# Unit 2 of a recommendation tower: gathers unbroken, rows transposed first, far products between gathers, and the last MLP over two banks

## The chip, the cores and the metric

The kernel runs on one core of one Trainium2 chip. The metric is the device time of one execution in microseconds (us). The kernel before takes 340.53 us, the median of 3 runs (340.1 to 340.95).

## The reference, cut to what matters

For each of 512 samples, 32 embedding rows of 16 floats are gathered from 32 tables. Three layers of a compressed interaction network follow, and a small MLP on their sums:

```python
e = jnp.stack([tbl_0[ids[:, 0]], ..., tbl_31[ids[:, 31]]], axis=1)     # (512, 32, 16)
x0 = xk = e
outs = []
for W in (W0, W1, W2):                                                # W: (32, hk, 64)
    xk = relu(einsum('bmd,bhd,mhk->bkd', x0, xk, W))                  # (512, 64, 16)
    outs.append(sum(xk, axis=2))                                      # (512, 64)
h = concatenate(outs + [dense_ctx], axis=1)                           # 3*64 + 16 = 208
h = maximum(h @ W_top1 + b_top1, 0)                                   # 512 wide
h = maximum(h @ W_top2 + b_top2, 0)                                   # 256 wide
y = h @ W_top3
```

All of it is float32.

## The kernel before, in words

The samples are worked through in nine units: units 0 and 1 of 32 samples, units 2 to 8 of 64. Samples and the 16 embedding places together are the free axis, so a unit is 512 or 1024 columns wide, in two tiles. There is no scheduler: each of the five engines has its own program, written out in order, and they meet in semaphores. An instruction that waits holds up all that stands behind it on its engine.

The rows of a unit come to life in these steps:

1. POOL (GpSimd) issues indirect DMAs, `gather` (L359): 8 for a small unit, 16 for a large one, into `gath`. There are two such buffers, so the gathers of unit p wait until unit p-2 is transposed.
2. PE (TensorE) transposes them by matmuls with an identity, `transpose_x0` (L716), once the last of them has landed.
3. ACT (ScalarE) copies the result to `x0_t` (L487) and issues two DMAs that write it to a scratch tensor in HBM (L490, L492), all in `copy_x0`.
4. SP waits for these and reads the rows back in many shifted copies: `x0rep` (L281), the blocks `x0sh_own` (two buffers) and `x0sh_shared` (L293), and `x0far` (L288). A block also waits until PE has done with what stood in its place, a unit or two earlier (`p2_used`).

Each layer is products on DVE (VectorE), and for some chunks on POOL, which PE multiplies by the weights:

- layer 0 of unit p: two DVE products (L607) from `x0sh_own` and from a copy of `x0rep` that ACT put in PSUM (L499), and one product of `x0far` by POOL, `far_products` (L385; DVE for unit 0); PE sums them (L695, L746).
- layer 1: eight DVE products (L620) of all blocks with x1, into a ring of five places, and PE behind it (L695).
- layer 2: the blocks are multiplied in place by x2, by DVE (L631, L636) and, for chunks 8, 9 and for large units 2, 3, by POOL (L392) once ACT has made `x2_sb`; PE behind them (L695).

ACT spreads a layer's result over the partitions for the next one, `spread` (L435), and keeps a copy in `relu_z`, `keep_z` (L446). POOL adds the 16 embedding places of that copy up to z in three steps, `sum_z` (L368). Each block of 128 samples has its MLP: PE folds z (`fold_z01` L777, `fold_z2` L783), then `mlp_h1` (L798, L804), `mlp_h2` (L817) and `mlp_y` (L825), with ACT in between (L507, L512, L518, L525, L531). They are put between the groups of layer 2 of later units; the last block's stand alone at the program's end, with a few matmuls of the identity (`keep_busy`, L702) between them.

In the main loop over p, DVE does layer 1 of unit p, layer 0 of unit p+1, layer 2 of unit p. PE does the same, and within layer 2 of unit p it transposes unit p+2 ahead of a group n: `{0: 5, 1: 4}.get(p, 1)`. ACT does `layer1_done(p)`, `layer0_done(p + 1)`, `copy_x0(p + 2)`, then `layer2_done(p)`. POOL places the gathers among its products and sums by a small table, `before` and `after`.

## Time and profile before

| what | value |
|---|---|
| median of 3 runs | 340.53 us (340.1 to 340.95) |
| profiled execution, own time | 339.62 us |
| its span, first to last instruction | 337.8 us |
| PE busy | 303.2 us (90%) |
| DVE busy | 291.1 us (86%) |
| POOL busy | 233.9 us (69%) |
| ACT busy | 93.6 us (28%) |
| mean granted TensorE clock | 0.985 of full speed |

Times within the span are counted from its start. A busy engine is one with an instruction under way; a wait is shown with the instruction that ended it. PE's matmuls are two records each (float32), and their ends are modelled.

### The profile page before, as it was taken

To read this page: it belongs to the slowest core of one execution; us is meant where nothing else is said; L and a number is where in the kernel's file an instruction comes from. 1 tells how busy PE (TensorE), PEld (TensorE's weight loads), DVE (VectorE), ACT (ScalarE), POOL (GpSimd) and SP (SyncE) were. 2 spreads that over 40 slices of the span, in tenths; PEclk is the share of its full clock that TensorE was granted. 3 is DMA by queue.
4 is the path that set the end of the run, shared out by engine and by line. 5 is a ranking of instruction groups with operands and counts; after the bars stand their busy time and mean duration, and the time that the engine had idled before them with its cause. 6 is when DMAs were issued, how large, how long until landed. Compare 5 with 4: busy or idle time off the path is not lost.

```text
span 337.8 us, 4489 instructions
## 1 busy us (share of the span) xinstructions
PE 303.2 (90%) x1766; PEld 142.0 (42%) x1766; DVE 291.1 (86%) x169; ACT 93.6 (28%) x183; POOL 233.9 (69%) x246
## 2 busy tenths in 40 slices
PE   0296799499899989999999999999999999999996
PEld 0183466154223335443334356433343465433246
DVE  2017799599999999999999999999999999996950
ACT  1001241430155013702180117220730236006102
POOL 4777787787758887797789776978794207900940
PEclk9999879989999999999999999999999999999999
DMA  6569667987995995179907992779459913200000
GB/s 216 148 190 379 212 245 237 394 350 256 349 408 163 419 405 199 53 263 402 386 12 274 368 404 69 256 278 408 173 185 420 416 76 126 124 0 2 0 0 2
DMA packets 23791, 78.27 MB, mean 232 GB/s; under 512 B 11509, under 2 KB 16121, under 8 KB 18522
## 3 DMA queue, kind: packets, MB, share of 16 engines
q1 hardware_dynamic: 12466, 75.35, 57.7%
q10 hardware_dynamic: 7208, 1.58, 2.3%
q0 software_dynamic: 4096, 1.06, 2.3%
q8 instruction: 14, 0.23, 0.3%
q14 instruction: 7, 0.06, 0.0%
HBM read 76.40 MB, written 1.57 MB: 231 GB/s over the span
## 4 chain that ended last, share of the span: by engine, by line
PE 42%; POOL 23%; issue 11%; DVE 11%; DMA 10%; ACT 2%; SPq 1%; ACTq 0%; DVEq 0%; POOLq 0%
PE acc L695 31%; POOL gath L359 20%; DMA gath<-table,rows_sb 5%; DVE ring L620 4%; DVE x0sh_own L636 3%; PE x_ps L695 3%; DMA x0far<-x_scratch 3%; DVE x0sh_shared L636 3%; PE aux L817 2%; POOL relu_z L368 2%; DMA x_scratch<-x_t 2%; ACT x_ps L435 1%; PE aux L716 1%; DVE x0sh_shared L631 1%; POOL x0sh_own L392 1%
## 5 line engine op out<-in xcount | busy, mean ns | idle before, releaser
L695 PE MATMUL acc<-ring,w_sb 128*64 128x512 f32 (+1 forms) x720 | 150.1, 564 | 12.4 <-DVE ring L607 9.2
L359 POOL DMA_INDIRECT gath<-table,rows_sb x128 | 121.8, 951 | 39.4 <-issue 33.0
L620 DVE TENSOR_TENSOR ring<-x0sh_own,x_ps 128x2048 f32<-128x2048 f32 (+1 forms) x54 | 106.6, 2044 | 0.0
L392 POOL TENSOR_TENSOR x0sh_own<-x0sh_own,x_sb 128x1024 f32<-128x1024 f32 (+1 forms) x34 | 75.5, 2255 | 35.1 <-ACT x_sb L435 35.1
L695 PEld LDWEIGHTS acc<-ring,w_sb 128*64 128x64 f32 x720 | 60.4, 142 | 93.7 <-issue 61.9
L695 PE MATMUL acc<-x0sh_own,w_sb 128*64 128x512 f32 (+1 forms) x384 | 75.8, 542 | 0.3 <-DVE x0sh_own L636 0.3
L636 DVE TENSOR_TENSOR x0sh_own<-x0sh_own,x_ps 128x2048 f32<-128x2048 f32 (+1 forms) x36 | 68.1, 1955 | 0.0
L435 ACT ACTIVATE x_ps<-acc 64x512 f32<-64x512 f32 (+1 forms) x70 | 36.9, 527 | 79.8 <-PE acc L695 61.8
L607 DVE TENSOR_TENSOR ring<-x0sh_own,aux 128x2048 f32<-128x2048 f32 (+1 forms) x18 | 36.3, 2046 | 23.6 <-DMA x0sh_own<-x_scratch 18.3
L695 PEld LDWEIGHTS acc<-x0sh_own,w_sb 128*64 128x64 f32 x384 | 27.1, 137 | 41.9 <-issue 34.2
L620 DVE TENSOR_TENSOR ring<-x0sh_shared,x_ps 128x2048 f32<-128x2048 f32 (+1 forms) x18 | 36.0, 2044 | 0.0
L368 POOL TENSOR_TENSOR relu_z<-relu_z 128x128 f32<-128x128 f32 (+2 forms) x48 | 26.2, 545 | 7.8 <-ACT relu_z L446 5.7
L695 PE MATMUL acc<-x0sh_shared,w_sb 128*64 128x512 f32 (+1 forms) x128 | 26.8, 540 | 0.0
L446 ACT ACTIVATE relu_z<-acc 128x512 f32<-128x512 f32 (+1 forms) x26 | 14.3, 548 | 40.2 <-PE acc L695 39.6
L636 DVE TENSOR_TENSOR x0sh_shared<-x0sh_shared,x_ps 128x2048 f32<-128x2048 f32 (+1 forms) x11 | 20.7, 1894 | 2.8 <-ACT x_ps L435 2.8
L716 PE MATMUL aux<-ident,gath 128*64 128x128 f32 x64 | 5.8, 291 | 17.4 <-DMA gath<-table,rows_sb 17.4
L435 ACT ACTIVATE x_sb<-relu_z 64x512 f32<-64x512 f32 (+1 forms) x36 | 20.9, 581 | 1.3
L631 DVE TENSOR_TENSOR x0sh_shared<-x0sh_shared,x_ps 128x1024 f32<-128x1024 f32 (+1 forms) x16 | 16.7, 1083 | 1.1 <-ACT x_ps L435 1.1
L499 ACT ACTIVATE aux<-x0rep 128x512 f32<-128x512 f32 x16 | 9.0, 593 | 23.8 <-DMA x0rep<-x_scratch 23.6
L695 PEld LDWEIGHTS acc<-x0sh_shared,w_sb 128*64 128x64 f32 x128 | 10.0, 137 | 7.4 <-issue 5.1
L716 PEld LDWEIGHTS aux<-ident,gath 128*64 128x64 f32 x64 | 4.0, 140 | 21.6 <-issue 15.3
L695 PE MATMUL x_ps<-x0sh_own,w_sb 128*64 128x512 f32 x48 | 10.7, 596 | 0.3 <-DVE x0sh_own L636 0.3
(53 smaller groups left out, 125.2 us busy)
## 6 DMA issues: line engine op xcount, KB each, us to landing
x0sh_own<-x_scratch SPq DMA_DIRECT2D x14, 2048.0 KB, 16.0
x0sh_own<-x_scratch SPq DMA_DIRECT2D x18, 1024.0 KB, 7.3
x0sh_shared<-x_scratch SPq DMA_DIRECT2D x7, 2048.0 KB, 7.8
x0rep<-x_scratch SPq DMA_DIRECT2D x7, 512.0 KB, 3.7
gath<-table,rows_sb POOLq DMA_INDIRECT x128
x0sh_own<-x_scratch SPq DMA_DIRECT2D x4, 512.0 KB, 5.2
x0sh_shared<-x_scratch SPq DMA_DIRECT2D x2, 1024.0 KB, 8.8
w_sb<-w SPq DMA_DIRECT2D x2, 512.0 KB, 5.8
```

The source lines that it names most:

```text
L359: pool.indirect_dma_start(out=gath[p % 2][:, D * jj:D * jj + D], out_offset=None, in_=table, in_offset=bass.IndirectOffsetOnAxis(ap=rows_s ...
L368: nc.gpsimd.tensor_tensor(out, a, b, ALU.add).then_inc(then, 1)
L392: nc.gpsimd.tensor_tensor(chunk, chunk, x2_sb[:, 0:width(p)], ALU.mult).then_inc(p2_pool, 1)
L435: last = nc.scalar.activation(x[64 * half:64 * half + 64, step * t:step * t + n], src[64 * t:64 * t + 64, 0:n], ACT.Relu)
L446: nc.scalar.activation(relu_z[l][:, 0:n], src[:, 0:n], ACT.Relu).then_inc(acc_read, 1)
L499: last = nc.scalar.activation(aux[:, TILE * t:TILE * t + TILE], x0rep[:, TILE * t:TILE * t + TILE], ACT.Copy)
L607: nc.vector.tensor_tensor(ring_slot(p, turn), x0_chunks(p, GC * n, GC), over(aux, p, GC), ALU.mult).then_inc(ring_ready, 1)
L620: nc.vector.tensor_tensor(by_tile(ring_slot(p, turn), p), by_tile(x0_chunks(p, GC * g, GC), p), over_tiles(x1_ps, p, GC), ALU.mult).then_i ...
L631: nc.vector.tensor_tensor(half, half, x2_half, ALU.mult).then_inc(p2_dve, 1)
L636: nc.vector.tensor_tensor(chunk, chunk, over_tiles(x2_ps, p, n), ALU.mult).then_inc(p2_dve, 1)
L695: last = nc.tensor.matmul(to[64 * t:64 * t + 64, 0:n], w, prod[:, n * t:n * t + n], start=start, stop=stop)
L716: last = nc.tensor.matmul(x0_ps(p)[64 * t:64 * t + 64, P * jh:P * jh + P], gath[p % 2][:, P * jh + 64 * t:P * jh + 64 * t + 64], ident[:], ...
```

## The change

POOL: all 16 gathers of unit 2 are issued without a break; the sum z of layer 0, unit 0, which stood after the first eight, comes after unit 1's far products. `far_products(2)` stands ahead of the last four gathers of unit 3 and no longer behind them. The sum z of layer 2, unit 2, comes after four gathers of unit 5 and no longer after seven. PE: the rows of unit 2 are transposed ahead of group 0 of layer 2 of unit 0, and no longer ahead of group 5. ACT: their copy and its two DMAs stand ahead of `layer0_done(1)`, and no longer behind it. At the end: `fold_z01` of the last block is ahead of the last group of layer 2; the first half of its `mlp_h1` is ahead of the fold of z2; its h1 lies over two PSUM banks, and ACT and PE take it in two halves; the second half of its h2 is made by DVE, in a bank of its own; three in place of seven `keep_busy` matmuls.

```diff
+        def h1_ps(i, c):
+            at = TILE * (c // 2) + P * (c % 2) if i == NB - 1 else P * c
+            return (x2_ps if i == NB - 1 else aux)[:, at:at + P]
+        def h2_ps(i, n):
+            at = 0 if i == NB - 1 and n == 1 else TILE + P * n
+            return aux[:, at:at + P]
...
-                before, after = {0: ((2, 2, 2, 2), 4), 1: ((4, 8, 0, 0), 4)}.get(p, ((3, 3, 3, 3), 4))
+                before, after = {0: ((8, 0, 0, 0), 4), 1: ((4, 8, 0, 0), 4)}.get(p, ((3, 3, 3, 3), 4))
...
-                if p == 0:
-                    sum_z(0, 0)
+                if p == 3:
+                    sum_z(2, 2)
                 gather(before[0])
...
-                if 1 <= p < NU - 1:
+                if 1 <= p < NU - 1 and p != 3:
                     sum_z(p - 1, 2)
-                gather(before[1])
+                if p == 1:
+                    gather(before[1] // 2)
+                    far_products(2)
+                gather(before[1] - before[1] // 2 if p == 1 else before[1])
...
                 if p == 0:
                     far_products(1)
+                    sum_z(0, 0)
...
+            def finish_last_h1():
+                for half in range(2):
+                    act.wait_ge(h1_mm, NB + half)
+                    if half == 0:
+                        act.wait_ge(h2_mm, NB - 1)
+                    nc.scalar.activation(h1[:, 2 * half:2 * half + 2, :],
+                                         x2_ps[:, TILE * half:TILE * half + 2 * P].rearrange("p (c n) -> p c n", n=P),
+                                         ACT.Relu).then_inc(h1_ready, 1)
...
                 layer1_done(p)
+                if p == 0:
+                    copy_x0(2)
                 if p + 1 < NU:
                     layer0_done(p + 1)
-                if p + 2 < NU:
+                if p and p + 2 < NU:
                     copy_x0(p + 2)
...
-            sum_z(NU - 2, 2, 0)
-            sum_z(NU - 1, 1, 1)
+            sum_z(NU - 1, 1, 0)
+            sum_z(NU - 2, 2, 1)
+            dve.wait_ge(h2_mm, NB)
+            nc.vector.tensor_scalar(h2[:, 1, :], h2_ps(NB - 1, 1), bt2_sb[:, 1:2], 0.0, ALU.add, ALU.max).then_inc(h2_last, 1)
...
-                    if p + 2 < NU and n == {0: 5, 1: 4}.get(p, 1):
+                    if p + 2 < NU and n == {0: 0, 1: 4}.get(p, 1):
                         transpose_x0(p + 2)
...
+                    if p == NU - 1 and n == NG - 1:
+                        fold_z01(NB - 1)
                     layer2_group(p, n)
-            fold_z01(NB - 1)
-            keep_busy(4, bank(NU - 1, 1))
-            fold_last_z2()
             pe.wait_ge(mlp_in_ready, 2 * NB - 1)
             mlp_h1_01(NB - 1)
+            fold_last_z2()
+            keep_busy(2, bank(NU - 1, 1))
             pe.wait_ge(mlp_in_ready, 2 * NB)
             mlp_h1_2d(NB - 1)
-            keep_busy(3, bank(NU - 1, 1))
+            keep_busy(1, bank(NU - 1, 1))
             mlp_h2(NB - 1)
             mlp_y(NB - 1)
```

The order on POOL from the start, in the kernel before: `gath` is a gather's target (24 are units 0 and 1 and the first half of unit 2), `relu_z` and `z` are a sum, `x0sh_own` is POOL's part of layer 2 of unit 0.

```order
6 L359 DMA gath<-table,rows_sb 128x16 x24
7 L368 ISA
8 L368 TENSOR_TENSOR relu_z<-relu_z 128x128
9 L368 TENSOR_TENSOR relu_z<-relu_z 128x64
10 L368 TENSOR_TENSOR z_0<-relu_z 128x32
11 L359 DMA gath<-table,rows_sb 128x16 x8
12 L385 TENSOR_TENSOR x0far<-x0far 128x64
13 L392 TENSOR_TENSOR x0sh_own<-x0sh_own,x_sb 128x512 x2
```

The same place in the changed kernel, whose lines lie a little further down the file:

```order
6 L366 DMA gath<-table,rows_sb 128x16 x32
7 L392 ISA
8 L392 TENSOR_TENSOR x0far<-x0far 128x64
9 L375 TENSOR_TENSOR relu_z<-relu_z 128x128
10 L375 TENSOR_TENSOR relu_z<-relu_z 128x64
11 L375 TENSOR_TENSOR z_0<-relu_z 128x32
12 L399 TENSOR_TENSOR x0sh_own<-x0sh_own,x_sb 128x512 x2
```

The sum of three adds moved from the middle of unit 2's gathers to behind unit 1's far products.

ACT at the same time, before: `x_ps` is a spread of x1 or x2, `relu_z` what `keep_z` writes, `x_t` the copy of a unit's transposed rows and `x_scratch` its two DMAs.

```order
14 L435 ACTIVATE x_sb<-relu_z 64x256 x4
15 L435 ACTIVATE x_ps<-acc 64x256 x4
16 L446 ACTIVATE relu_z<-acc 128x256
17 L487 ACTIVATE x_t<-aux 128x256
18 L490 DMA x_scratch<-x_t 128x4x64
19 L492 DMA x_scratch<-x_t 128x2x64
20 L446 ACTIVATE relu_z<-acc 128x256
```

And in the changed kernel:

```order
14 L446 ACTIVATE x_sb<-relu_z 64x256 x4
15 L498 ACTIVATE x_t<-aux 128x256
16 L501 DMA x_scratch<-x_t 128x4x64
17 L503 DMA x_scratch<-x_t 128x2x64
18 L446 ACTIVATE x_ps<-acc 64x256 x4
19 L457 ACTIVATE relu_z<-acc 128x256 x2
```

The copy of unit 2's rows and its two DMAs moved ahead of the spread of unit 1's x1 and the copy for unit 1's z, which POOL's next sum reads.

PE at the program's end, in the changed kernel, from the next to last groups of layer 2 on (`x_ps<-x0sh_own`):

```order
88 L721 MATMUL x_ps<-x0sh_own,w_sb 64x512 x12
89 L803 MATMUL aux<-z_1,fold_sb 64x128 x2
90 L721 MATMUL x_ps<-x0sh_own,w_sb 64x512 x4
91 L824 MATMUL x_ps<-mlp_in,wt_sb 128x128 x4
92 L815 MATMUL aux<-z_1,fold_sb 64x64
93 L818 MATMUL aux<-relu_z,fold_sb 64x64 x8
94 L728 MATMUL acc<-ident 128x128 x2
95 L830 MATMUL x_ps<-mlp_in_2d,wt_sb 128x128 x4
96 L728 MATMUL acc<-ident 128x128
97 L847 MATMUL aux<-h,wt_sb 128x128 x8
98 L857 MATMUL aux<-h,wt_sb 1x128 x2
```

Before, rows 89 and 90 stood the other way round, row 91 stood behind row 93, and four and three identity matmuls stood where two and one stand now.

## Rows read from the trace of the kernel before

**Rows 1.** The page, part 1: busy time, share of the span, instructions.

```profile
PE 303.2 (90%) x1766; PEld 142.0 (42%) x1766; DVE 291.1 (86%) x169; ACT 93.6 (28%) x183; POOL 233.9 (69%) x246
```

**Rows 2.** Timeline of DVE: start, duration, line and operation [idle before, releaser].

```profile
51.72 6.87 DVE L620 TENSOR_TENSOR ring<-x0sh_own,x_ps 128x1024 f32<-128x1024 f32 x6
...
63.93 2.29 DVE L607 TENSOR_TENSOR ring<-x0sh_own,aux 128x2048 f32<-128x2048 f32 x1 [3.08 <-issue]
67.00 2.29 DVE L607 TENSOR_TENSOR ring<-x0sh_own,aux 128x2048 f32<-128x2048 f32 x1 [0.79 <-DMA x0sh_own<-x_scratch]
...
99.17 2.35 DVE L631 TENSOR_TENSOR x0sh_shared<-x0sh_shared,x_ps 128x1024 f32<-128x1024 f32 x2
```

**Rows 3.** Timeline of PE: units 0 to 3, one place of unit 7.

```profile
46.53 1.91 PE L695 MATMUL acc<-x0sh_shared,w_sb 128*64 128x256 f32 x16
50.85 0.62 PE L716 MATMUL aux<-ident,gath 128*64 128x128 f32 x8
...
66.36 5.35 PE L695 MATMUL acc<-ring,w_sb 128*64 128x512 f32 x16 [4.37 <-DVE ring L607]
...
76.69 0.66 PE L716 MATMUL aux<-ident,gath 128*64 128x128 f32 x8 [0.65 <-DMA gath<-table,rows_sb]
...
94.91 1.94 PE L695 MATMUL acc<-ring,w_sb 128*64 128x512 f32 x8 [0.26 <-DVE ring L620]
...
120.58 3.60 PE L695 MATMUL acc<-ring,w_sb 128*64 128x512 f32 x16
125.59 0.32 PE L783 MATMUL aux<-z,fold_sb 128*64 128x128 f32 x1 [1.41 <-POOL z L368]
...
138.90 0.61 PE L716 MATMUL aux<-ident,gath 128*64 128x128 f32 x8
...
245.80 0.66 PE L716 MATMUL aux<-ident,gath 128*64 128x128 f32 x8 [0.49 <-DMA gath<-table,rows_sb]
```

**Rows 4.** Timeline of POOL: gathers, far products, its part of layer 2.

```profile
32.69 0.94 POOL L359 DMA_INDIRECT gath<-table,rows_sb  x1 [0.30 <-issue]
...
43.84 0.94 POOL L359 DMA_INDIRECT gath<-table,rows_sb  x1 [0.30 <-issue]
...
50.08 0.98 POOL L359 DMA_INDIRECT gath<-table,rows_sb  x1
...
70.91 0.48 POOL L385 TENSOR_TENSOR x0far<-x0far 128x128 f32<-128x128 f32 x1
...
102.59 9.37 POOL L392 TENSOR_TENSOR x0sh_own<-x0sh_own,x_sb 128x1024 f32<-128x1024 f32 x4 [3.36 <-ACT x_sb L435]
```

**Rows 5.** The chain that ended last: a gather from issue to landing.

```profile
69.96 6.69 DMA gath<-table,rows_sb
...
172.16 2.28 DMA gath<-table,rows_sb
```

**Rows 6.** Timeline of ACT, units 0 to 2.

```profile
46.80 1.46 ACT L435 ACTIVATE x_ps<-acc 64x256 f32<-64x256 f32 x4 [2.83 <-PE acc L695]
...
51.50 0.38 ACT L487 ACTIVATE x_t<-aux 128x256 f32<-128x256 f32 x1 [2.84 <-PE aux L716]
...
52.32 1.15 ACTq L492 DMA_DIRECT2D x_scratch<-x_t  x1
```

**Rows 7.** Stretch of 1 us, PE alone: PE busy, PEclk, DMA share, GB/s.

```profile
67.00:68.00 1.00, 1.00 (x5) 0.50 0.99 400
```

**Rows 8.** Timeline of the end, PE and ACT.

```profile
329.86 1.16 PE L798 MATMUL x_ps<-mlp_in,wt_sb 128*128 128x128 f32 x8
330.85 1.06 PE L804 MATMUL x_ps<-mlp_in_2d,wt_sb 81*128 81x128 f32 x8
332.60 2.05 PE L817 MATMUL aux<-h,wt_sb 128*128 128x128 f32 x16
...
331.95 0.60 ACT L518 ACTIVATE h<-x_ps 128x512 f32<-128x512 f32 x1 [1.71 <-PE x_ps L804]
334.69 0.62 ACT L525 ACTIVATE h<-aux,bt_sb 128x128 f32<-128x128 f32 x2 [2.14 <-PE aux L817]
```

More of the change, by code:

```diff
@@ L166, in build @@
         h2_ready = sem("h2_ready")
+        h2_last = sem("h2_last")
         y_mm = sem("y_mm")
@@ L173, in z2_ps @@
             return aux[0:K, TILE:TILE + P] if i == NB - 1 else aux[0:K, P:2 * P]
-        def h1_ps(i):
-            return x2_ps[:, 0:TILE] if i == NB - 1 else aux[:, 0:TILE]
+        def h1_ps(i, c):
[4 more added lines that the diff above has]
+            return aux[:, at:at + P]
         def x0_ps(u):
@@ L415, in _ @@
                     pool.wait_ge(ring_ready, layer1_turn(p, 6) + 1)
-                if 1 <= p < NU - 1:
+                if 2 <= p < NU - 1:
                     far_products(p + 1)
@@ L517, in finish_h1 @@
                     act.wait_ge(h2_mm, i)
-                nc.scalar.activation(h1[:], h1_ps(i).rearrange("p (c n) -> p c n", n=P), ACT.Relu).then_inc(h1_ready, 1)
+                nc.scalar.activation(h1[:], aux[:, 0:TILE].rearrange("p (c n) -> p c n", n=P), ACT.Relu).then_inc(h1_ready, 1)
+            def finish_last_h1():
[6 more added lines that the diff above has]
+                                         ACT.Relu).then_inc(h1_ready, 1)
             def finish_h2(i):
@@ L523, in finish_h2 @@
                     act.wait_ge(y_mm, i)
-                for c in range(C2):
-                    last = nc.scalar.activation(h2[:, c, :], aux[:, TILE + P * c:TILE + P * c + P], ACT.Relu,
-                                                bias=bt2_sb[:, c:c + 1])
+                for c in range(1 if i == NB - 1 else C2):
+                    last = nc.scalar.activation(h2[:, c, :], h2_ps(i, c), ACT.Relu, bias=bt2_sb[:, c:c + 1])
                 last.then_inc(h2_ready, 1)
@@ L570, in _ @@
                     finish_y(i - 1)
+                if p == NU - 1:
+                    copy_z01(NB - 1)
                 layer2_done(p)
-            copy_z01(NB - 1)
             copy_z2(NB - 1)
-            finish_h1(NB - 1)
+            finish_last_h1()
             finish_h2(NB - 1)
@@ L646, in sum_z @@
                 dve.wait_ge(acc_read, unit(p, l) + 1)
+                if l == 1:
+                    dve.wait_ge(x2_sb_ready, p + 1)
                 nc.vector.tensor_tensor(r[:, 0:4 * s], r[:, 0:4 * s], r[:, 4 * s:8 * s], ALU.add).then_inc(z_last, 1)
@@ L797, in mlp_h1_01 @@
                 for c in range(C1):
-                    nc.tensor.matmul(h1_ps(i)[:, P * c:P * c + P], wt1_sb[:, 0, P * c:P * c + P], mlp_in_01[:],
-                                     start=(c == 0), stop=False, skip_group_check=True)
+                    nc.tensor.matmul(h1_ps(i, c), wt1_sb[:, 0, P * c:P * c + P], mlp_in_01[:],
+                                     start=(c == 0 or i == NB - 1 and c == 2), stop=False, skip_group_check=True)
             def mlp_h1_2d(i):
@@ L803, in mlp_h1_2d @@
                 for c in range(C1):
-                    last = nc.tensor.matmul(h1_ps(i)[:, P * c:P * c + P], wt1_sb[0:rows, 1, P * c:P * c + P],
+                    last = nc.tensor.matmul(h1_ps(i, c), wt1_sb[0:rows, 1, P * c:P * c + P],
                                             mlp_in_2d[0:rows, i, :], start=False, stop=True, skip_group_check=True)
+                    if i == NB - 1 and c == 1:
+                        last.then_inc(h1_mm, 1)
                 last.then_inc(h1_mm, 1)
@@ L815, in mlp_h2 @@
                 for c in range(C1):
+                    if i == NB - 1 and c == 2:
+                        pe.wait_ge(h1_ready, NB + 1)
                     for n in range(C2):
-                        last = nc.tensor.matmul(aux[:, TILE + P * n:TILE + P * n + P], wt2_sb[:, c, P * n:P * n + P],
-                                                h1[:, c, :], start=(c == 0 and n == 0), stop=(c == C1 - 1),
+                        last = nc.tensor.matmul(h2_ps(i, n), wt2_sb[:, c, P * n:P * n + P],
+                                                h1[:, c, :], start=(c == 0 and (n == 0 or i == NB - 1)), stop=(c == C1 - 1),
                                                 skip_group_check=True)
@@ L824, in mlp_y @@
                 for c in range(C2):
+                    if i == NB - 1 and c == 1:
+                        pe.wait_ge(h2_last, 1)
                     last = nc.tensor.matmul(y_ps, wt3_sb[:, c:c + 1], h2[:, c, :], start=(c == 0), stop=(c == C2 - 1))
```

## The prediction

> **What bounds the kernel now.** I read the page first: PE is busy for 90% of the span [rows 1], so the end moves only by time that PE stands still or works slowly. Then the timelines. DVE's shows two waits for the blocks of unit 2, 3.08 and 0.79 us [rows 2], its last ones for data. PE's shows waits for gathers ahead of the transposes (0.65 in unit 3, 0.49 in unit 8), one of 1.41 for POOL's z of unit 2, and a wait of 4.37 for DVE in the same stretch as DVE's [rows 3]. The chain of waits shows why gathers matter: one of them takes 2.28 us from issue to landing in a quiet stretch and 6.69 in a stretch where the DMA engines are full [rows 5, 7]. So four engines hand each other unit 2 and unit 3: POOL gathers, PE transposes, ACT copies, SP loads. After that PE and DVE have little room, and the end is a serial MLP.
>
> **The change part by part.**
>
> Gathers of unit 2. The last would have followed a gather at 32.69 by eight pitches of 1.25 (0.94 and 0.30 idle), at 42.7; the sum in between put it at 43.84 [rows 4]. Gain 1.1. Landing: 2.28 to 6.69 later [rows 5], 45.0 to 49.4; nothing shows it here, since PE comes late enough not to wait at 50.85 [rows 3]. I take 47.4, between the two, as unit 1's loads are just ending then.
>
> Transposes first. PE is free for them at 46.53 [rows 3], waits to 47.4 and needs 0.66, so they end at 48.1. The same work goes away at 50.85; layer 2 of unit 0 starts 1.5 late (bounds: 0.5 late if the rows are there, 3.5 at 49.4).
>
> ACT. Copy and two DMA issues now run ahead of unit 1's x1. From copy to second issue it is 0.82, and that issue takes 1.15 [rows 6]: the spread starts at about 50.2 in place of 46.80 and ends, 1.46 later, at 51.7. DVE asks for x1 at 51.72 [rows 2]. I cost it at nothing, and the cover is just used up: each later us of landing is one us of DVE.
>
> Queued behind that spread is ACT's copy for z of unit 1 (spread of 1.46 and copy together end 1.9 after the spread's start, so now at 52.1), and behind this POOL's sum, 1.3 with the gap to the first gather of unit 3. These gathers start at 53.4 in place of 50.08 [rows 4]: 3.3 late (2.7 if the second issue takes half as long).
>
> Loads of unit 2. ACT's copy is at 48.1 in place of 51.50, 3.4 early. Blocks also wait for PE's groups of layer 2 of unit 0, which come 1 late less the transposes ahead of them; I take 2.3 early for DVE, of the 3.87 that its two waits hold (bounds 0 and 3.87).
>
> Far products of unit 2. POOL did them at 70.91 behind 16 gathers [rows 4]; now behind 12, at 70.91 + 3.3 - 4 x 1.25 = 69.2. PE's layer 0 of unit 2, which needs them, is then not held. But their 0.48 and a short gap of 0.2 stand ahead of the last four gathers.
>
> Gathers of unit 3. Last issue: 69.96 + 3.3 + 0.7 = 73.9. Landing 76.2 to 80.6 by the two rows. The DMA share is 0.99 [rows 7], and unit 2's loads, then its shared block, fill the engines until about 80. I take 79.9, nearer to 6.69, because 69.96 is this very gather. Before, it landed at 76.65.
>
> PE at these transposes. It came there at 76.04 (76.69 less the wait) [rows 3]; with far products and blocks about 1.9 earlier it comes at 74.1 and waits 5.8. What follows then runs slowly: after the wait of 4.37, 16 records took 5.35 at a granted clock of 0.50, the 1.2 GHz level, where 16 others take 3.60 [rows 3, 7]. Price 1.7.
>
> From transposes to the end of unit 2's layer 1 PE took 76.69 to 96.85 (94.91 + 1.94), 20.2, in part at DVE's pace; unhindered the last four groups of layer 2 (3.5, small) and eight of layer 1 at 1.75 each (16 records 3.60, less overlap) are 14.0, with the transposes 17.7. New end: 79.9 + 17.7 + 1.7 = 99.3, 2.4 late.
>
> What is late next. DVE's layer 2 of unit 2 needs ACT's first half of x2, 1.2 after that: 100.5 in place of 99.17 [rows 2], 1.3 late; its gain of 2.3 is gone. POOL's layer 2 waited 3.36 for ACT's `x2_sb` at 102.59 [rows 4]; 2.4 late. The 9.37 of products, two sums and 16 gathers of unit 5 follow on POOL without a gap that could take it up. Unit 5 landed just before PE asked for it at 138.90 without a wait [rows 3]; with 0.5 of room, PE is 1.9 late there.
>
> z of unit 2 after four gathers: PE's 1.41 goes away. It counts nothing in the sum, since PE then waits for unit 5; up to 1.4 if unit 5 is not late.
>
> The rest. Waits for gathers such as 0.49 at unit 8 [rows 3] take up part of a delay: 1.9 becomes about 1.4 at the end (bounds 0.9 and 1.9).
>
> The end. `mlp_h1_01` (1.16) leaves the chain, as it fills the place of four identity matmuls: `mlp_h1_2d` starts at 330.4 in place of 330.85, after the two that are left, 0.4 early. ACT's relu of 0.60 came between its end and `mlp_h2` at 332.60 [rows 8]; with halves, the first starts half a us earlier and the second runs beside PE: 0.6. The two activations of 0.62 become one on ACT beside one on DVE: 0.3. Sum 1.3. DVE's one from PSUM isn't shown in this shape; between 0 and 0.6 it loses or gains at most 0.3. Handing over halves adds two waits; bounds of the end 0.5 and 1.6.
>
> **Sum.** Against the profiled execution, 339.62 (span 337.8 and 1.82 around it): 339.62 + 1.4 - 1.3 = 339.7. It stood 0.91 under the median, so 340.6 on the scale of 340.53.
>
> **Rivals.**
>
> Quick landing: unit 3's gathers take 2.28, as in the quiet stretch. For it: unit 2's loads run earlier, so the last gathers may meet free engines; against it: 6.69 for this gather, under a load that is the same. They land at 76.2; PE waits 2.1, and a slow stretch, if one follows, falls where DVE sets the pace. DVE keeps its 2.3. POOL is free for layer 2 of unit 2 about 1.0 early (unit 4's gathers start some 2.8 late but save the wait for far data, and POOL had 3.36 of room), unit 5 lands 1.0 early, and PE, without the 1.41, follows: 1.0 gained. With the end, 2.3: 338.2. The Trainium skill (DMA: Bandwidth & Descriptors, Anatomy of one DMA — SWDGE (gpsimd) path) gives an indirect DMA a fixed 2.0 us and bytes over 436 GB/s, which for 8 KB is 2.02 whatever else runs; by that rule this rival is the forecast. The trace agrees with it at 2.28 and not at 6.69.
>
> Slower: the rows of unit 2 land at 49.4 (2 later). Place: PE's new wait at 46.53. All that stood on the edge moves by 2: x1 of unit 1 is 1.9 late for DVE, unit 3's gathers start 5.3 late, PE's unit 2 ends 4.4 late, unit 5 as much; at the end 3.0. With the end of the program, 1.7 slower: 342.2. It decides from a landing of 48.7 on, where the loss passes the 1.3 of the end by 1.0. For it: unit 1's loads run until about 48; against it: the gathers are issued 1.1 earlier than those that were in place at 50.85.
>
> The end gives little: it is a chain of short steps, and only 0.5 comes. Then 341.4, within the bound below.
>
> **How the numbers follow.** A measurement of this kernel can tell 0.3%, about 1.0 us, from no change. Forecast 340.6: 0.43, with the range 339.5 to 341.5. Quick landing 338.2: 0.33. Slower 342.2: 0.19. The end gives little: 0.05. Most of quick landing and some of the forecast's lower edge are faster: 0.36; slower 0.21 with a little of the forecast's upper edge; the rest, 0.43, no change. The range of 8 in 10 goes from just over quick landing's time with some of its cases beyond, 338.2, to 342.0, short of the slower case's worst.
>
> **What would show it.** Timeline of PE: transposes of unit 2 at 47 to 48 with a wait under 1.5; those of unit 3 near 80 after a wait of 5 to 6, then a stretch of granted clock 0.50 (near 76 without one: quick landing). Timeline of POOL: unit 3's first gather at 53, not 50. DVE: the waits 3.08 and 0.79 nearly gone, layer 2 of unit 2 at 100 to 101. PE: no wait at the fold of z2 of unit 2, a new one at unit 5's transposes. The end: from the last group of layer 2 to the last activation 1.3 shorter. The prediction is wrong if POOL's gathers of unit 3 start at 50 to 51, or if PE's delay of unit 3 is taken up before unit 5.

## The result and the profile after

The changed kernel took 342.62 us (median of 20 runs, 339.87 to 344.76) against 340.5 of the kernel before, run beside it. The ratio is 1.0072, with an interval of 1.0049 to 1.0095: slower by 0.7%, some 2.4 us. A second measurement gave 343.17 us and 1.0098 (1.0060 to 1.0136). The forecast was 340.6, no change, with a range up to 342.0. Single runs of one kernel spread by about 1% to either side, so medians decide here, and a trace shows one execution only. Medians are of all runs; ratios and their intervals leave out the runs over 1.5% above the fastest of their kernel.

Two executions of the changed kernel were traced: the first took 342.32 us, the second 341.79. The busy times of the page, to set beside [rows 1]: PE 1.8 us more, its weight loads (PEld, which overlap PE) 5.2 more, the others within 0.8.

```profile
PE 305.0 (90%) x1758; PEld 147.2 (43%) x1758; DVE 291.9 (86%) x170; ACT 93.8 (28%) x183; POOL 233.3 (69%) x246
```

PE's timeline in the first trace, from the transposes of unit 2 to those of unit 5, answers to [rows 3]; start, duration, line, operation, and in brackets the idle time before it and its releaser:

```profile
48.75 1.12 PE L742 MATMUL aux<-ident,gath 128*64 128x128 f32 x8 [1.51 <-issue]
...
71.28 1.27 PE L772 MATMUL acc<-x0far,w_sb 128*64 128x128 f32 x16 [2.56 <-POOL x0far L392]
...
77.73 0.66 PE L742 MATMUL aux<-ident,gath 128*64 128x128 f32 x8 [0.22 <-DMA gath<-table,rows_sb]
...
107.32 1.12 PE L742 MATMUL aux<-ident,gath 128*64 128x128 f32 x8 [4.32 <-DMA gath<-table,rows_sb]
108.23 3.63 PE L721 MATMUL acc<-x0sh_shared,w_sb 128*64 128x512 f32 x8
...
122.64 3.60 PE L721 MATMUL acc<-ring,w_sb 128*64 128x512 f32 x16
...
129.72 0.27 PE L809 MATMUL aux<-z,fold_sb 128*64 128x128 f32 x1
...
142.67 0.65 PE L742 MATMUL aux<-ident,gath 128*64 128x128 f32 x7
```

The same transposes of unit 4 in the kernel before, which [rows 3] does not show:

```profile
104.42 0.66 PE L716 MATMUL aux<-ident,gath 128*64 128x128 f32 x8 [0.59 <-DMA gath<-table,rows_sb]
```

At unit 3 PE is 1.0 late (77.73 against 76.69). The loss stands at unit 4: a wait of 4.32 for its rows in place of 0.59, which makes PE 2.9 late, and then a stretch at half the clock: eight records take 3.63 that took 1.89 elsewhere. From the transposes to the row at 122.64 it is 15.3 (12.5 in the kernel before), and PE is 5.7 late. The z of unit 2 is in time (129.72 has no wait; 1.41 before), which gives some of it back. PE reaches unit 5's transposes at 142.67 in place of 138.90 [rows 3], 3.8 late, without a wait there.

Why the rows of unit 4 are late is seen on POOL, whose timeline in the same trace answers to [rows 4]:

```profile
47.75 0.85 POOL L375 TENSOR_TENSOR relu_z<-relu_z 128x128 f32<-128x128 f32 x2
...
53.64 0.85 POOL L375 TENSOR_TENSOR relu_z<-relu_z 128x128 f32<-128x128 f32 x2 [4.71 <-ACT relu_z L457]
...
54.97 0.98 POOL L366 DMA_INDIRECT gath<-table,rows_sb  x1
```

The sum at 53.64 waits for the Relu of ACT's line 457. ACT's timeline, to [rows 6] (ACTq is its queue of DMA issues):

```profile
49.91 0.38 ACT L498 ACTIVATE x_t<-aux 128x256 f32<-128x256 f32 x1 [6.57 <-PE aux L742]
50.32 0.37 ACTq L501 DMA_DIRECT2D x_scratch<-x_t  x1
50.72 0.85 ACTq L503 DMA_DIRECT2D x_scratch<-x_t  x1
51.70 1.46 ACT L446 ACTIVATE x_ps<-acc 64x256 f32<-64x256 f32 x4 [1.40 <-issue]
53.18 0.38 ACT L457 ACTIVATE relu_z<-acc 128x256 f32<-128x256 f32 x1
```

PE waits until 48.75 for the rows of unit 2 (its own row gives no releaser; with the same order in the first kernel under "The clock" below, the gather ended this wait, 5.17 after its issue). ACT copies them at 49.91, issues two DMAs, does unit 1's spread, and only at 53.18 the Relu of unit 1 for which POOL has stood idle 4.71. So unit 3's first gather starts at 54.97 in place of 50.08: 4.9 late. POOL issues gathers back to back from there on, and unit 4's last one is still 3.5 late (101.76 against 98.28). POOL's layer 2 of unit 2, which had waited 3.36 [rows 4], then starts where it did (102.72 against 102.59).

DVE, to [rows 2], got what the change was to give it, and gained nothing by it: no wait at the two products that had waited 3.08 and 0.79, yet layer 2 of unit 2 starts 0.84 early only, and the lead is lost at unit 4.

```profile
53.19 6.87 DVE L642 TENSOR_TENSOR ring<-x0sh_own,x_ps 128x1024 f32<-128x1024 f32 x6 [0.70 <-ACT x_ps L446]
...
62.25 4.48 DVE L629 TENSOR_TENSOR ring<-x0sh_own,aux 128x2048 f32<-128x2048 f32 x2
...
98.33 2.35 DVE L653 TENSOR_TENSOR x0sh_shared<-x0sh_shared,x_ps 128x1024 f32<-128x1024 f32 x2
```

The end, PE's row first and ACT's last, in the kernel before (two rows that are not in [rows 8]):

```profile
327.58 1.16 PE L702 MATMUL acc<-ident 128*128 128x128 f32 x8
...
336.00 0.27 ACT L531 ACTIVATE y_sb<-aux 1x128 f32<-1x128 f32 x1 [0.69 <-PE aux L825]
```

The same stretch of the changed kernel, from `mlp_h1_01`, which now follows layer 2's last group, to the last activation:

```profile
331.68 1.16 PE L824 MATMUL x_ps<-mlp_in,wt_sb 128*128 128x128 f32 x8
...
334.51 1.06 PE L830 MATMUL x_ps<-mlp_in_2d,wt_sb 81*128 81x128 f32 x8
...
338.74 0.27 ACT L550 ACTIVATE y_sb<-aux 1x128 f32<-1x128 f32 x1 [0.69 <-PE aux L857]
```

From the point where PE has done both layer 2's last group and `fold_z01` to the last activation it was 8.42 and is 7.06: 1.36 gained. So 4.1 late before the end (331.68 against 327.58), less 1.36, is 2.7, which is the difference of the spans (340.5 against 337.8).

The second trace loses the same in another place:

```profile
48.20 0.66 PE L742 MATMUL aux<-ident,gath 128*64 128x128 f32 x8 [1.99 <-issue]
...
80.88 1.12 PE L742 MATMUL aux<-ident,gath 128*64 128x128 f32 x8 [5.95 <-DMA gath<-table,rows_sb]
81.79 5.01 PE L721 MATMUL acc<-x0sh_own,w_sb 128*64 128x256 f32 x32
...
106.66 0.66 PE L742 MATMUL aux<-ident,gath 128*64 128x128 f32 x8
...
143.09 0.66 PE L742 MATMUL aux<-ident,gath 128*64 128x128 f32 x8 [1.38 <-DMA gath<-table,rows_sb]
```

Here unit 3's rows bring the wait, 5.95 with a slow stretch behind it, and unit 4's bring none. Unit 5's transposes are again 4.2 late. The first trace alone would have named unit 4 as the place; what the two have in common is POOL, where unit 3's first gather starts at 54.06 and 54.97. The chain of waits of the second trace has the gather itself: its issue, and the time until its rows have arrived (its landing).

```profile
74.27 6.56 DMA gath<-table,rows_sb
...
139.74 3.31 DMA gath<-table,rows_sb
...
247.05 2.28 DMA gath<-table,rows_sb
```

### The profile page after: what moved, and what is told of

The parts are those of the page before. It is cut to its first block, busy times and chain, and to the rows that moved or that the text cites. A ratio compares the mean times of both kernels' runs of the same rounds, so it can differ in the third digit from the quotient of the medians.

```text
span 340.5 us, 4474 instructions
## 1 busy us (share of the span) xinstructions
PE 305.0 (90%) x1758; PEld 147.2 (43%) x1758; DVE 291.9 (86%) x170; ACT 93.8 (28%) x183; POOL 233.3 (69%) x246
## 4 chain that ended last, share of the span: by engine, by line
PE 37%; POOL 22%; DVE 15%; issue 13%; DMA 9%; ACT 3%; ACTq 0%; SPq 0%; DVEq 0%; POOLq 0%
PE acc L721 27%; POOL gath L366 19%; DVE x0sh_own L658 5%; DVE ring L642 5%; DMA gath<-table,rows_sb 5%; PE x_ps L721 3%; DVE x0sh_shared L658 3%; PE aux L847 2%; ACT x_ps L446 2%; POOL relu_z L375 2%; DMA x0sh_own<-x_scratch 2%; DMA x_scratch<-x_t 2%; PE aux L742 1%; DVE x0sh_shared L653 1%; POOL x0sh_own L399 1%
## 5 line engine op out<-in xcount | busy, mean ns | idle before, releaser
L721 PE MATMUL acc<-ring,w_sb 128*64 128x512 f32 (+1 forms) x720 | 145.6, 555 | 6.7 <-DVE ring L629 5.3
L721 PEld LDWEIGHTS acc<-ring,w_sb 128*64 128x64 f32 x720 | 61.8, 139 | 82.1 <-issue 58.8
L446 ACT ACTIVATE x_ps<-acc 64x512 f32<-64x512 f32 (+1 forms) x70 | 36.9, 527 | 72.8 <-PE acc L721 49.8
L721 PE MATMUL acc<-x0sh_shared,w_sb 128*64 128x512 f32 (+1 forms) x128 | 31.4, 616 | 0.0
L742 PE MATMUL aux<-ident,gath 128*64 128x128 f32 x64 | 6.9, 329 | 23.2 <-DMA gath<-table,rows_sb 21.7
L742 PEld LDWEIGHTS aux<-ident,gath 128*64 128x64 f32 x64 | 4.8, 161 | 27.2 <-issue 17.1
L721 PEld LDWEIGHTS acc<-x0sh_shared,w_sb 128*64 128x64 f32 x128 | 12.4, 163 | 8.8 <-issue 6.2
L772 PE MATMUL acc<-x0far,w_sb 128*64 128x128 f32 (+1 forms) x144 | 9.7, 275 | 2.6 <-POOL x0far L392 2.6
```

Source lines behind the costliest of these rows:

```text
L446: last = nc.scalar.activation(x[64 * half:64 * half + 64, step * t:step * t + n], src[64 * t:64 * t + 64, 0:n], ACT.Relu)
L721: last = nc.tensor.matmul(to[64 * t:64 * t + 64, 0:n], w, prod[:, n * t:n * t + n], start=start, stop=stop)
L742: last = nc.tensor.matmul(x0_ps(p)[64 * t:64 * t + 64, P * jh:P * jh + P], gath[p % 2][:, P * jh + 64 * t:P * jh + 64 * t + 64], ident[:], ...
L772: done = nc.tensor.matmul(to[64 * t:64 * t + 64, f * c:f * c + f], w0_sb[:, N0 + FG // 2 * t + c, :], x0far[:, 0, 0:f], start=False, stop= ...
```

## Experiments

The theory is that of the **gathers' chain**: unit 2's rows first on PE and ACT makes POOL wait for unit 1's Relu, unit 3's and unit 4's gathers start late, and PE waits for rows of unit 3 or 4. The rivals: PE's own order at units 0 to 2 (held layer 2, slow stretches, far products), and an end that loses. Each kernel starts from the changed one, but for those that are, or build on, the end's edits alone.

**The end alone** (the kernel before with the diff's hunks on the last MLP and the order of DVE's two last sums).

```diff
-            fold_z01(NB - 1)
-            keep_busy(4, bank(NU - 1, 1))
-            fold_last_z2()
...
+            mlp_h1_01(NB - 1)
+            fold_last_z2()
+            keep_busy(2, bank(NU - 1, 1))
```

> The kernel before with the edits at the program's end alone. In the changed kernel the last group of layer 2 ends 4.1 us later than before and the last activation 2.74 later, so the end gives back 1.36. All theories that put the loss into units 0 to 4: 1.2 to 1.5 us faster than before, units 0 to 8 as before. A theory in which the end's edits lose (a DVE activation or two more waits that do not show): no gain, or slower than before.

Measured: 338.61, ratio 0.9946 (0.9923 to 0.9969). Once more at the end of the study:

> The kernel before with the end's edits alone, a second time, beside the repaired kernel: 337.8 to 339.3 us, ratio to the kernel before 0.993 to 0.997. All theories agree here.

338.89, ratio 0.9958 (0.9924 to 0.9991). So the end's edits gain 1.2 to 1.6, and the middle of the change costs about 4. The rival of a losing end falls.

**Unit 3's first gathers ahead of the sum that waits.**

```diff
                 sum_z(p, 1)
+                if p == 0:
+                    gather(after)
                 sum_z(p + 1, 0)
-                gather(after)
+                if p:
+                    gather(after)
```

> The changed kernel, in which POOL issues the first four gathers of unit 3 ahead of its sum z of layer 0 of unit 1, which waited 4.71 us for ACT. Theory of the gathers' chain (that wait makes the gathers of units 3 and 4 late, PE stands 4.3 us at unit 4's transposes and then runs slowly): unit 3's first gather at 49 to 50 and not 54.97, unit 4's last one 1 to 3 us earlier than 101.76, PE's wait at unit 4's transposes under 2.5, and 2 to 4 us faster than the changed kernel, so 0 to 1.5 faster than before. Rival, PE itself (the slow stretches at 44.8 to 51.6 and 72.1 to 75.5 and the 2.56 wait for far products set the end): less than 0.5 us gained.

Measured: 337.41, ratio 0.9924 (0.9897 to 0.9951), about 5 us under the changed kernel, of which nothing else was undone; 2 to 4 were foretold. In what follows it is called the repaired kernel. POOL in its trace:

```profile
47.47 0.85 POOL L375 TENSOR_TENSOR relu_z<-relu_z 128x128 f32<-128x128 f32 x2
48.40 0.25 POOL L375 TENSOR_TENSOR z<-relu_z 128x32 f32<-128x32 f32 x1
48.80 0.98 POOL L366 DMA_INDIRECT gath<-table,rows_sb  x1
...
53.55 0.87 POOL L375 TENSOR_TENSOR relu_z<-relu_z 128x128 f32<-128x128 f32 x2
```

The four gathers fill the time of the wait, and at 53.55 the Relu (done at 52.8) is there. PE still waits, for rows that land while it has nothing else, but it leaves both places early:

```profile
76.37 1.12 PE L745 MATMUL aux<-ident,gath 128*64 128x128 f32 x8 [4.05 <-DMA gath<-table,rows_sb]
...
103.00 0.66 PE L745 MATMUL aux<-ident,gath 128*64 128x128 f32 x8 [1.30 <-DMA gath<-table,rows_sb]
...
137.87 0.66 PE L745 MATMUL aux<-ident,gath 128*64 128x128 f32 x8 [1.00 <-DMA gath<-table,rows_sb]
```

A wait of 4.05 here and one of 4.32 in the changed kernel read alike; what counts is when the wait ends, for units 4 and 5 1.4 and 1.0 ahead of the kernel before (104.42, and 138.90 of [rows 3]) in the one, 2.9 and 3.8 behind it in the other. A second measurement:

> The changed kernel with unit 3's first four gathers ahead of the sum, a second time: 336.5 to 338.5 us, ratio to the kernel before 0.989 to 0.995. Theory of the gathers' chain: 1 us or so under the end's edits alone, which run beside it. If the first measurement was luck: level with them or above.

337.54, ratio 0.9934 (0.9901 to 0.9967). This is a version that beats both kernels. Over both measurements (24 and 23 runs) it lies 1.1 us under the end's edits alone by the means (interval 0.4 to 1.7).

**ACT's copy back behind unit 1's layer 0**, PE's transposes still first.

```diff
-                if p == 0:
-                    copy_x0(2)
                 if p + 1 < NU:
                     layer0_done(p + 1)
-                if p and p + 2 < NU:
+                if p + 2 < NU:
                     copy_x0(p + 2)
```

> The changed kernel, with ACT's copy of unit 2's rows back behind the spread of unit 1's x1; PE still transposes unit 2 first. Theory of the gathers' chain: ACT's z copy of unit 1 no longer waits for the gathers of unit 2, POOL's wait of 4.71 goes, unit 3's first gather at 50 to 51; 2 to 4 us faster than the changed kernel. Rival, PE itself: PE's wait of 1.5 for unit 2's rows and the slow stretch after it remain, so less than 0.5 us gained.

Measured: 338.51, ratio 0.9942 (0.9917 to 0.9968). ACT's order alone takes 4 us away: it is by ACT that the cost comes. Its traced execution (341.69) was 3 us above its median, so little is read from it: POOL's wait for that Relu is gone, but its layer 2 of unit 0 is late by other waits, unit 3's first gather stands at 52.81, and unit 3's rows are late.

**PE's transposes back too** (at the sixth group of layer 2 of unit 0).

```diff
-                    if p + 2 < NU and n == {0: 0, 1: 4}.get(p, 1):
+                    if p + 2 < NU and n == {0: 5, 1: 4}.get(p, 1):
```

> The changed kernel with both parts of unit 2's rows put back behind layer 2 of unit 0: TensorE's transposes at its sixth group, ScalarE's spread behind unit 1's layer 0. What is left of the middle is the unbroken gathers, the far products and the two sums. Against it stands the kernel with ScalarE's part alone put back (338.5 us). Theory of the gathers' chain: ScalarE's order is what matters, because it holds the Relu on which GpSimd's sum waits; TensorE's place of the transposes is worth under 1 us here, so 337.5 to 339.5 us, and unit 3's first gather starts at 50 to 52 us. Rival: the transposes' place decides by itself (wait for unit 2's landing with layer 2 of unit 0 held), and putting it back gains another 1.5 to 3 us: 335.5 to 337 us.

Measured: 339.04, ratio 0.9968 (0.9933 to 1.0002): level with the one before. With ACT's copy back, PE's place of the transposes costs nothing that shows. The rival of PE's order falls as the cause of the 4 us; the early transposes without the early copy gain nothing either.

**The unbroken gathers alone**, on the end's edits:

```diff
-                before, after = {0: ((2, 2, 2, 2), 4), 1: ((4, 8, 0, 0), 4)}.get(p, ((3, 3, 3, 3), 4))
+                before, after = {0: ((8, 0, 0, 0), 4), 1: ((4, 8, 0, 0), 4)}.get(p, ((3, 3, 3, 3), 4))
...
-                if p == 0:
-                    sum_z(0, 0)
...
                 if p == 0:
                     far_products(1)
+                    sum_z(0, 0)
```

> The kernel before with the end's edits and the unbroken gathers of unit 2 (sum of unit 0 behind them) alone. The last gather ends 1.1 us earlier and nothing asks for it early, since TensorE's transposes stay at the sixth group. Theory of the gathers' chain: GpSimd's order behind it costs the same time, unit 3's first gather stands at 50, so 338 to 339 us, no difference from the end's edits alone. Rival: an unbroken run of gathers, or the sum of unit 0 behind them, costs by itself (the z of unit 0 later, DMA engines busier): 339.5 us or more.

338.52, ratio 0.9952 (0.9922 to 0.9982): level with the end's edits alone, as expected.

**The early far products alone**, on the end's edits:

```diff
+                if p == 1:
+                    gather(before[1] // 2)
+                    far_products(2)
-                gather(before[1])
+                gather(before[1] - before[1] // 2 if p == 1 else before[1])
...
-                if 1 <= p < NU - 1:
+                if 2 <= p < NU - 1:
                     far_products(p + 1)
```

> The kernel before with the end's edits and unit 2's far products between unit 3's gathers alone. The four last gathers of unit 3 come 0.6 us later, the far products about 5 us earlier. Put back in the other kernel they cost 2.6 us. Theory of the gathers' chain, with TensorE at the far products no later than VectorE lets it: in the kernel before TensorE came to them at 71 and waited nothing, so 338 to 339 us, no difference. Rival: they hold back what follows on GpSimd (layer 2 of unit 1) and in that way VectorE, and early ones gain also here: 336 to 337.5 us.

339.34, ratio 0.9957 (0.9925 to 0.9988): again level with the end's edits alone. **And put back** in the repaired kernel (the same diff the other way):

> Unit 3's first four gathers ahead of the sum, as in the kernel of 337.4 us, and unit 2's far products put back behind all of unit 3's gathers. Those products then start at about 71 instead of 65.7 us, and TensorE wants them at 67.8, so it waits about 3.5 us there; but behind it it waited 4.05 for unit 3's rows in that kernel, so if the rows bound, nothing is lost: 337 to 338 us (theory of the gathers' chain, which counts only the landing, and even gains the 0.6 that the last four gathers come earlier). Rival, that the early far products are what repaid: the wait of 3.5 is added to the time, less what the rows' wait gives back, 338.5 to 340.5 us.

340.04, ratio 0.9959 (0.9916 to 1.0003), runs from 336.05 to 342.75. The median speaks for the rival, that early far products help once rows come early. But four of its 12 runs lie over 341.4, the other eight have a median of 338.2, and the interval overlaps that of the repaired kernel. Open.

**z of unit 2 back** behind three gathers, in the repaired kernel:

```diff
-                if p == 3:
-                    sum_z(2, 2)
                 gather(before[0])
...
-                if 1 <= p < NU - 1 and p != 3:
+                if 1 <= p < NU - 1:
```

> Unit 3's first four gathers ahead of the sum, and the sum of layer 2 of unit 2 put back behind the first three gathers of that stage. In the kernel of 337.4 us the early sum did not wait on GpSimd (118.9 us), and TensorE did not wait for z at 122.6. Put back, the sum comes 1.7 to 3.3 us later and TensorE waits 0.7 to 1.4 us for z again, as in the kernel before. If that wait is on the path: 338 to 339 us. If VectorE, which is nearly full there, sets the pace (the prediction counted this wait at nothing): 337.4 again, within 0.5.

> The fastest so far (336.62, unit 3's first four gathers ahead of the sum, the sum of layer 2 of unit 2 back behind three gathers) a second time, for its interval and a trace that is like its median. All theories: 336.3 to 337.5 us, ratio to the kernel before 0.988 to 0.993. In the trace unit 3's rows make TensorE wait up to 4 us, unit 4's under 2.4, and z of unit 2 is late by 0.7 to 1.4 without cost.

336.62 in 7 runs (0.9900, 0.9863 to 0.9938), then 339.42 in 12 (0.9984, 0.9953 to 1.0014). The two disagree by more than their intervals, so whether PE's wait for that z is on the path is not settled.

**The lateness made by itself.** The end's edits alone, with POOL held ahead of unit 3's first gather:

```diff
                 sum_z(p + 1, 0)
+                if p == 0:
+                    pool.wait_ge(ident_in, 16)
+                    for j in range(9):
+                        add(spare[:], ident[:], ident[:], spare_step)
+                        pool.wait_ge(spare_step, j + 1)
                 gather(after)
```

> The kernel before with the end's edits alone (338.6 us), plus some 4.9 us of GpSimd additions on a spare tile ahead of unit 3's first gather, which does what the wait of 4.71 did in the changed kernel, with nothing else of the middle changed. The additions read the identity and change no result. Theory of the gathers' chain: unit 3's first gather at 54 to 55 us, unit 4's at 80 to 82, TensorE waits 3 to 6 us in all for the rows of units 3 and 4, and the time is 341 to 343 us, nearly all of what the middle of the change costs. Rival, TensorE's own order at units 0 to 2 (held layer 2, wait for unit 2's rows and far products): this kernel has none of it, so its time stays within 1 us of 338.6.

344.88, ratio 1.0147 (1.0115 to 1.0179): 6.1 above the end alone, more than foretold. The first gather stands at 54.86, but far products are late as well, and PE shows both:

```profile
76.17 1.09 PE L773 MATMUL acc<-x0far,w_sb 128*64 128x128 f32 x16 [4.30 <-POOL x0far L394]
...
110.03 0.66 PE L743 MATMUL aux<-ident,gath 128*64 128x128 f32 x8 [3.67 <-DMA gath<-table,rows_sb]
```

So once more with the far products early:

> The kernel before with the end's edits, the early far products of unit 2, and 4.2 us of GpSimd additions on a spare tile ahead of unit 3's first gather. The additions change no result. Against it stands the same without additions (339.3 us). Theory of the gathers' chain: unit 3's first gather at 54 to 55 us, no wait over 1.5 us for far products, waits of 3 to 6 us for the rows of unit 3 or 4, 342 to 344 us. Rival, that the 344.9 of the kernel with additions and late far products was the wait for far products: 339 to 340.5 us here.

346.78, ratio 1.0149 (1.0086 to 1.0212), in 6 runs from 342.8 to 347.38; 342 to 344 was foretold. The wait for far products is down to 1.40, and the added time has not gone with it:

```profile
72.29 1.09 PE L776 MATMUL acc<-x0far,w_sb 128*64 128x128 f32 x16 [1.40 <-POOL x0far L394]
83.23 1.12 PE L746 MATMUL aux<-ident,gath 128*64 128x128 f32 x8 [6.39 <-DMA gath<-table,rows_sb]
...
132.74 0.32 PE L813 MATMUL aux<-z,fold_sb 128*64 128x128 f32 x1 [3.05 <-POOL z L377]
```

Nothing of the change's order on PE and ACT is in this kernel. POOL held by 4.2 (unit 3's first gather stands at 55.96, 5.9 later than in the kernel before) costs more than the whole middle of the change; this kernel also pays 3.05 for z, which the changed kernel's moved sum avoids.

**The changed kernel a second time**, whose trace is shown above:

> The changed kernel itself, a second time, as the scale for the others on this chip and for a second trace. Both theories: ratio to the kernel before 1.005 to 1.009 (342 to 343.5 us). Theory of the gathers' chain: GpSimd waits again over 3 us for ScalarE's Relu of unit 1 (line 457) ahead of unit 3's first gather, that gather starts 4 to 5 us later than in the kernel before (50.1), unit 4's first gather 3 to 4 us later than 77.5, and TensorE waits 3 to 5 us for unit 4's rows near 103 to 107 us. Rival, TensorE itself: the extra time stands in slow stretches and in the wait for unit 2's far products ahead of 77 us, and unit 4's wait is small in this second trace.

The chain's first part came as foretold (POOL's wait 3.99, unit 3's first gather 4.0 late). Unit 4's wait of 3 to 5 did not: it stood at unit 3.

**The clock.** Multiplications of the identity ahead of the wait for unit 4's rows (`p == 4`), then for those of units 3 and 4:

```diff
-                pe.wait_ge(gathered[p % 2], gathered_until(p))
...
+                if p in (3, 4):
+                    keep_busy(16, x0_ps(p))
+                pe.wait_ge(gathered[p % 2], gathered_until(p))
```

> The changed kernel, with 16 matmuls of the identity by itself (0.27 us each, 4.4 in all) on PE ahead of its wait for the gathers of unit 4, into the place that the transposes then write; they are the only difference. Theory that half of the loss is the slow stretch after that wait (granted clock 0.50 from 106.2 to 113.0; layer 2 of unit 2 took 2.8 us more): the clock stays at 1.0 there and the kernel is 2 to 3 us faster than the changed one, about as fast as before. Rival, the gathers' lateness alone sets the end, and PE's slowness falls where it waits anyway: less than 0.7 gained.

> The changed kernel with 16 multiplications of the identity ahead of the waits for the rows of unit 3 and of unit 4, in place of idle time; they change no result. The rows land no earlier. If the slow clock behind these waits is a part of the loss (1.7 to 2.8 us by the two traces of the changed kernel): 339.5 to 341 us, and the granted clock stays at full in the stretches behind both waits. If the lateness of the rows alone is the price: 342 to 343.5 us, full clock or not.

343.25 in 6 runs (337.33 to 344.29, no ratio), then 342.48, ratio 1.0067 (1.0035 to 1.0099). By the medians nothing is gained. But the six runs of the first kernel stand in two groups, 337.33 and 338.99, and 343.09 to 344.29, while none of 26 runs of the changed kernel is under 339.8. The one of 338.99 is the traced one. PE's timeline in it:

```profile
102.21 3.84 PE L728 MATMUL aux<-ident 128*128 128x128 f32 x32
106.69 0.66 PE L744 MATMUL aux<-ident,gath 128*64 128x128 f32 x8 [0.63 <-DMA gath<-table,rows_sb]
...
119.19 3.60 PE L721 MATMUL acc<-ring,w_sb 128*64 128x512 f32 x16
...
139.22 0.65 PE L744 MATMUL aux<-ident,gath 128*64 128x128 f32 x7
```

Here unit 3's first gather starts at 54.07, as late as in the changed kernel, unit 3's rows bring a wait of 0.28 only, and unit 4's rows let PE go at 106.69, 2.3 later than before. But the granted clock stays at 1.00 behind that wait, the 12.5 from there to 119.19 is what the kernel before takes, and PE is 0.3 late at unit 5 in place of 3.8. So where unit 4's rows bind, as in the first trace of the changed kernel, the stretch at 0.50 is 2.8 of the loss (15.3 less 12.5). Which wait holds the four runs over 343 is not known, as none of them was traced.

PE's timeline in the second kernel's trace:

```profile
76.31 3.84 PE L728 MATMUL aux<-ident 128*128 128x128 f32 x32
82.67 0.66 PE L744 MATMUL aux<-ident,gath 128*64 128x128 f32 x8 [2.53 <-DMA gath<-table,rows_sb]
...
108.16 3.84 PE L728 MATMUL aux<-ident 128*128 128x128 f32 x32
111.93 0.66 PE L744 MATMUL aux<-ident,gath 128*64 128x128 f32 x8
```

Stretches of the same trace (us, PE busy, granted clock, DMA share, GB/s):

```profile
84.00:86.00 2.00, 2.00 (x12) 0.50 0.52 107
...
110.00:112.00 2.00, 2.00 (x20) 1.00 0.00 0
```

At unit 4 the clock is full where the changed kernel had 0.50, but no wait is left behind the multiplications, and the chain of waits of this trace runs through them (3.77): here they, and not the rows, held PE. At unit 3 the slow stretch came in spite of them. Over all executions the share of the clock stays open.

**All kernels together**, by the start of unit 3's first gather in the trace and the median: 48.8, 337.4 and 337.5 (repaired); 49.8 and 51.3, 338.6 and 338.9 (the end alone); 50.9, 338.5 (unbroken gathers); 50.3, 339.0 (rows back); 54.1 and 55.0, 343.2 and 342.6 (the changed kernel); 55.5, 342.5 (warmed); 54.9 and 56.0, 344.9 and 346.8 (POOL held). Then 49.1, 339.4 (z back, second run). Five kernels whose traced execution lay over 2.5 us from their median are not in this list. By the time of that execution they are 49.6, 337.2 (far products put back); 49.1, 341.5 (z back, first run); 52.6, 342.3 (far products alone); 52.8, 341.7 (ACT's copy back); 54.1, 339.0 (warmed at unit 4). The second and the last do not fit: POOL's start does not set the time alone.

## Why the prediction was wrong

**The end** was right: 1.3 forecast, 1.36 in the trace, 1.2 to 1.6 by itself.

**Gathers of unit 2** end 1.1 earlier, as forecast. Their landing was taken at 47.4; PE's transposes start at 48.75 and 48.20, 0.8 to 1.4 later. The failure begins here: 1.51 and 1.99 of waiting in place of 0.9, and ACT, whose cover was "just used up", hands it on to POOL. From the last issue at 42.81 to PE's start at 48.75 it is 5.9: of the two rows between which 47.4 was chosen, 6.69 was the nearer one.

**Unit 3's gathers start** 3.3 late by the forecast, 4.9 and 4.0 by the traces. The mechanism, ACT's copy ahead of the spread and POOL's sum behind both, was right and is what the repair removes.

**The wait at unit 3's transposes**, 5.8 until 79.9 with a slow stretch, came in the second trace almost to the number: 5.95 until 80.88. In the first the last gather went out at 75.17 when unit 2's loads were over (DMA share 0.19 from 74 to 76), and PE's wait was 0.22; then unit 4 paid. The prediction names the waits at units 3 and 8 and passes over unit 4's 0.59 at 104.42: unit 4's rows had no room either, and there POOL's lateness reached PE.

**Unit 2's far products** would not hold PE, the prediction said. They held it 2.56 in the first trace (forecast at 69.2, there at 70.75, behind the same late gathers) and 0.45 in the second. DVE's gain of 2.3 lies between the two traces: its layer 2 of unit 1 starts at 66.64 and 67.86, 69.21 before.

**What is carried to unit 5** is the term that was mis-sized: 1.9 there and 1.4 at the end were forecast; 3.8 and 4.2 there, 4.1 and 3.6 at the end (`mlp_h1_01` at 331.68 and 331.15) were measured. With 4.1 and 3.6 in place of 1.4 the prediction's own sum comes to 342.4 and 341.9, and the two executions took 342.32 and 341.79. That later waits take up 0.5 held in the second trace (0.6) and not in the first. In the second trace, step by step: rows of unit 3 land 1.0 later than taken, so POOL's layer 2 of unit 2 starts 3.7 late (106.28 against 102.59) in place of 2.4; unit 5's last gather goes out at 139.74, 3.65 late; and the 0.5 of room that was allowed was not there. 1.9, 1.3 for POOL and 0.5 for the room are 3.7 of the 4.2. The other 0.5 is the gather's own: from its issue to PE's start it is 3.35, and before it was at most 2.81 (136.09 to 138.90). In the first trace the delay comes by another way. POOL had none at layer 2 (102.72); its moved sum of z then waited 3.46 for unit 2's Relu and made unit 5's gathers late again, but their rows did not hold PE, which came 3.8 late by itself: 2.9 by unit 4's rows and 2.8 by the slow stretch, less what z and others gave back. The sum had a price of 1.7 for a slow stretch, at unit 3, and none at unit 4. "It counts nothing", for z, was right only where unit 5's rows bind.

**The rivals.** The slower one named the place and the mechanism, and its price of 342.2 lies 0.4 to 1.0 under the medians; it was given 0.19, and a point of decision at a landing of 48.7. PE's starts of 48.75 and 48.20 lie on both sides of it, and the two executions differ by 0.5 us, so no such point shows. Between the end alone and the changed kernel POOL's lateness and the time grow alike: in the list above, 54.5 less 50.5 at the gather, and 342.9 less 338.8 in time, are 4.0 and 4.1. It is no rule, as the execution of 338.99 with its gather at 54.07 shows. Quick landing happened in the first trace at unit 3 and saved nothing. The Trainium skill (DMA: Bandwidth & Descriptors, Anatomy of one DMA — SWDGE (gpsimd) path) gives a DMA issued from GpSimd a fixed 2.0 us and bytes over 436 GB/s. The 2.28 in the quiet stretch at 247.05 comes near it, the 6.56 at 74.27 does not.

## What to carry to other kernels

When a transfer's consumer is moved ahead on one engine, follow the work that it now delays to the in-order queue that issues the next transfers: a wait of 4.7 us on an engine that is 69% busy cost 4 us, because the gathers of the next two units stood behind it and PE, which is 90% busy, waited for them and then worked a stretch at half the clock. Put the issues that need nothing ahead of the sum that waits; here four gathers moved by one line turned a loss of 0.7% into a gain of 0.7%, of which the end's edits alone give some 0.5%. Trace a kernel twice before naming the place of a loss, since a delay that is carried along can be paid at different waits in different executions.

## What was not expected of the hardware

An indirect gather took 2.28 us from issue to landing in one stretch, 3.31 in another and 6.56 in a third of the same execution. The DMA engines' mean share was 0.08 in the first two (247 to 249, 139 to 143) and 0.84 in the third (74 to 81), so the mean load does not explain the 3.31. The slow clock went where the long wait went: behind unit 3's rows in the second trace, behind unit 4's in the first. The second trace's wait of 1.99 ahead of unit 2's transposes had the full clock behind it (1.00 from 48 to 50). Stretches of the second trace (us, PE busy, granted clock, DMA share, GB/s), 0.50 being the 1.2 GHz level:

```profile
80.00:82.00 2.00, 1.12 (x10) 0.50 0.10 41
82.00:84.00 2.00, 2.00 (x12) 0.50 0.40 71
```

And of the first, at the same level 28 us later:

```profile
108.00:110.00 2.00, 2.00 (x12) 0.50 0.09 18
110.00:112.00 2.00, 2.00 (x8) 0.50 0.40 80
```
